# A graph attention block on one core: block counts moved from VectorE to ScalarE, projection ahead of the bias rows, edge rows fetched a stage earlier

## The diff under test

- Node stage: Wk, Wv, Wq and the two vectors of the norm have a semaphore of their own (`w_in`); the weights are scaled from it, and the bias rows are multiplied after the first group's projection. The row-shaped biases count on `row_in`, and their use on `rows_done`.
- Block batches 3 and 4 are counted by ScalarE: Sign of (threshold - destination) with an accumulated sum, 20 instructions of 208 elements (`tally`), up to five to a group from group 15 on. VectorE turns the sums into pointers in `tallied`. `SORT` goes from 21 to 23, and the steps behind it too.
- POOL takes the residual additions from group 17 on, before from 22.
- `we3`'s clearing and its four loads, and the edge rows of windows 0 and 1, are in the node stage. `meta` shares memory with `blk`.
- Window stage: W1's bias matmuls and the scaling of the weights stand in slot 1, before ahead of slot 0.

```diff
-        WPREP = 2 * KC + 5
-        ADDS = 22
+        ADDS = 17
+        TALLY = 3
...
         COMPARE = [w + 5 for w in INDEX]
-        SORT = COMPARE[-1] + 2
+        TALLIED = {}
+        for n in range(TALLY * BATCH, COLS):
+            TALLIED.setdefault(max(COMPARE[n // BATCH], COMPARE[TALLY] + (n - TALLY * BATCH) // 3), []).append(n)
+        SORT = max(TALLIED) + 2
...
@@ sync
+            we3, part = keep["we3"], TURN - ROW
+            sp.wait_ge(we_zero, 1)
+            sp.dma_start(we3[0:ED, 0, 0:DH], t["We"]).then_inc(keep["we_in"], 16)
...
@@ gpsimd
             power(0)
-            pool.wait_ge(wprep, WPREP)
+            pool.wait_ge(rows_done, 5)
...
                 if w >= ADDS:
                     residuals(w)
+            pool.wait_ge(table_done, 6)
+            for v in range(2):
+                pool.indirect_dma_start(keep["edge"][v][:, 0:CAP[v], :].rearrange("p c n -> p (c n)"), None,
+                                        t["edges"][:, :],
+                                        bass.IndirectOffsetOnAxis(ap=keep["ptr"][:, v:v + 1].bitcast(U32), axis=0)
+                                        ).then_inc(keep["edge_in"][v], 16)
@@ scalar
+            def tally(j):
+                b, i = j // BATCH, j % BATCH
+                if i == 0:
+                    act.wait_ge(blk_in[b % DBB], 16 * BATCH * (b // DBB + 1))
+                if j > TALLY * BATCH:
+                    act.wait_ge(tally_done, j - TALLY * BATCH)
+                nc.scalar.activation(around[:], blk[b % DBB][:, i], ACT.Sign, bias=thr[:, j:j + 1], scale=-1.0,
+                                     accum_out=inside[:, j:j + 1]).then_inc(tally_done, 1)
...
                 for j in range(min(SIGNS + MORE * w, COLS), min(SIGNS + MORE * w + MORE, COLS)):
                     sign(j)
+                for j in TALLIED.get(w, ()):
+                    tally(j)
@@ tensor
-            pe.wait_ge(ident_done, 2)
-            pe.wait_ge(wprep, WPREP)
...
             for n in range(NW + 1):
                 if n < NW:
                     turn(n)
+                if n == 1:
+                    pe.wait_ge(wprep, KC)
                 if n:
                     project(n - 1)
+                if n == 1:
+                    bias_rows()
@@ vector
+            def tallied():
+                s = slice(TALLY * BATCH, COLS)
+                dve.wait_ge(tally_done, COLS - TALLY * BATCH)
+                nc.vector.scalar_tensor_tensor(out=inside[:, s], in0=twice[:, s], scalar=float(BLK), in1=inside[:, s],
+                                               op0=ALU.mult, op1=ALU.add).then_inc(found, 1)
+                dve.wait_ge(found, 2 * TALLY + 1)
+                nc.vector.tensor_scalar(ptr[:, s], inside[:, s], 0.5, 0.5 * BLK, ALU.mult, ALU.add).then_inc(found, 1)
...
-            dve.wait_ge(w_in, 13 * 16)
+            dve.wait_ge(w_in, 5 * 16)
+            for c in range(KC):
+                nc.vector.tensor_scalar(wn[:, c], wraw[:, c], lng[:, c:c + 1], None, ALU.mult).then_inc(wprep, 1)
+            shifts(0)
...
-                    if w == COMPARE[b]:
+                    if b < TALLY and w == COMPARE[b]:
                         compare(b)
-                    if w == COMPARE[b] + 1:
+                    if b < TALLY and w == COMPARE[b] + 1:
                         count(b)
                 if w == SORT:
+                    tallied()
                     degrees()
@@ window stage, gpsimd
-            edges(0)
             nodes(0)
-            edges(1)
             nodes(1)
@@ window stage, tensor (the same move on scalar and vector)
-            pe.wait_ge(w_in, 10 * 16)
-            for f in range(FC):
...
-            pe.wait_ge(wprep, WPREP)
             for w in range(LAST):
...
                 if len(todo) > 1:
                     turn(todo[1])
+                if w == 1:
+                    first_bias()
+                    pe.wait_ge(wprep, WPREP)
                 if inside(w - 1):
                     attention_out(w - 1)
```

More of the change, by code:

```diff
@@ L58 @@
 SLOTS = 54
+EDB = 3
 INFLIGHT = GS
@@ L150, in node_stage @@
         blk_no = sb("blk_no", [P, COLS], I32)
-        blk = [sb(f"blk{i}", [P, BATCH, BLK], I32) for i in range(DBB)]
+        shared = sb("shared", [P, max(DBB * BATCH * BLK, NW * META * NW)])
+        blk = [shared[:, i * BATCH * BLK:(i + 1) * BATCH * BLK].bitcast(I32).rearrange("p (i n) -> p i n", i=BATCH)
+               for i in range(DBB)]
         less = sb("less", [P, BATCH, BLK])
+        around = sb("around", [P, BLK])
         inside = sb("inside", [P, COLS])
@@ L168, in node_stage @@
         spot = sb("spot", [P, NW, P])
-        meta = sb("meta", [P, NW, META, NW])
+        meta = shared[:, 0:NW * META * NW].rearrange("p (j m w) -> p j m w", j=NW, m=META)
         most, diag = sb("most", [NW, 1]), sb("diag", [NW, NW])
@@ L178, in node_stage @@
         psum_a, psum_b = ps("n_pa", [P, 512]), ps("n_pb", [P, 512])
-        w_in, heads_in = sem("w_in"), sem("heads_in")
+        w_in, row_in, heads_in = sem("w_in"), sem("row_in"), sem("heads_in")
         x_in = [sem(f"x_in{i}") for i in range(XB)]
@@ L186, in node_stage @@
         wide_done, wprep, bias_ps = sem("wide_done"), sem("wprep"), sem("bias_ps")
+        rows_done, we_zero = sem("rows_done"), sem("we_zero")
+        tally_done = sem("tally_done")
         node_done, thr_done, sign_done, idx_done = sem("node_done"), sem("thr_done"), sem("sign_done"), sem("idx_done")
@@ L229, in _ @@
                              t[name].rearrange("(c p) n -> p c n", p=P)).then_inc(w_in, 16)
[L230 to L233, removed]
             with nc.allow_non_contiguous_dma(reason="256 numbers, once"):
@@ L236, in _ @@
                 sp.dma_start(lnb[:], t["ln1_b"].rearrange("(c p) -> p c", p=P)).then_inc(w_in, 16)
+            for n, name in enumerate(("bk", "bv", "bq")):
+                sp.dma_start(brow[:, n * D:(n + 1) * D],
+                             t[name].rearrange("(a n) -> a n", a=1).broadcast_to([P, D])).then_inc(row_in, 16)
+            sp.dma_start(be[:], t["be"].rearrange("(a n) -> a n", a=1).broadcast_to([P, DH])).then_inc(row_in, 16)
             for n, (name, by) in enumerate((("bo", "alpha"), ("b2", "beta"))):
                 sp.dma_start(later[:, n], t[name].rearrange("(a n) -> a n", a=1).broadcast_to([P, D])
-                             ).then_inc(w_in, 16)
+                             ).then_inc(row_in, 16)
                 sp.dma_start(ab[:, n:n + 1], t[by].rearrange("(a n) -> a n", a=1).broadcast_to([P, 1])
-                             ).then_inc(w_in, 16)
+                             ).then_inc(row_in, 16)
             load_x(1)
             load_x(2)
+            we3, part = keep["we3"], TURN - ROW
+            sp.wait_ge(we_zero, 1)
+            sp.dma_start(we3[0:ED, 0, 0:DH], t["We"]).then_inc(keep["we_in"], 16)
+            sp.dma_start(we3[ROW:TURN, 0, DH:2 * DH], t["We"][0:part, :]).then_inc(keep["we_in"], 16)
+            sp.dma_start(we3[0:ED - part, 1, DH:2 * DH], t["We"][part:ED, :]).then_inc(keep["we_in"], 16)
+            sp.dma_start(we3[ROW - part:ROW - part + ED, 1, 2 * DH:3 * DH], t["We"]).then_inc(keep["we_in"], 16)
             for w in range(NW):
@@ L284, in find @@
                     pool.wait_ge(idx_done, 2 * b + 2)
-                    if b >= DBB:
+                    if DBB <= b < DBB + TALLY:
                         pool.wait_ge(less_done, b - DBB + 1)
+                    assert b < DBB + TALLY
                 pool.indirect_dma_start(blk[b % DBB][:, i, :], None, t["dst"][:, :],
@@ L358, in _, with bias_rows @@
                     sign(j)
+                for j in TALLIED.get(w, ()):
+                    tally(j)
         @block.tensor
         def _(pe):
[L363 to L370, removed]
+            def bias_rows():
+                pe.wait_ge(wide_done, KC + 1)
+                for c in range(KC):
+                    pe.matmul(psum_a[:, 0:512], lnb_wide[:, c], wraw[:, c, 0:512], start=c == 0, stop=c == KC - 1)
+                for c in range(KC):
+                    last = pe.matmul(psum_b[:, 0:D], lnb_wide[:, c], wraw[:, c, 512:512 + D],
+                                     start=c == 0, stop=c == KC - 1)
+                last.then_inc(bias_ps, 1)
             pe.wait_ge(ident_done, 2)
-            pe.wait_ge(wprep, WPREP)
             def turn(w):
@@ L510, in count @@
                                                op0=ALU.mult, op1=ALU.add).then_inc(found, 1)
+            def tallied():
[5 more added lines that the diff above has]
+                nc.vector.tensor_scalar(ptr[:, s], inside[:, s], 0.5, 0.5 * BLK, ALU.mult, ALU.add).then_inc(found, 1)
             def degrees():
-                dve.wait_ge(found, 2 * NB)
+                dve.wait_ge(found, 2 * TALLY + 2)
                 nc.vector.tensor_tensor(deg[:], ptr[:, 1:COLS], ptr[:, 0:NW], ALU.subtract).then_inc(sort_done, 1)
@@ L639, in _ @@
```

(52 more changed lines are left out.)

## The program it belongs to

```python
# N = 6250 nodes, E = 106250 edges sorted by dst, D = 256, H = 8, DH = 32, ED = 64, FF = 1024
def gnn(x, edge_features, edge_weights, edge_index, ...):
    xn = layernorm(x, ln1_g, ln1_b)
    q, k, v = ((xn @ W + b).reshape(n, H, DH) for W, b in ((Wq, bq), (Wk, bk), (Wv, bv)))
    ep = edge_features @ We + be
    scores = einsum('ehd,ehd->eh', q[dst], k[src] + ep[:, None, :]) * DH ** -0.5 * edge_weights[:, None]
    attn = softmax of scores over the edges of one dst
    out = segment_sum(attn[:, :, None] * v[src], dst).reshape(n, D) @ Wo + bo
    x = x + alpha * out
    ff = gelu(layernorm(x, ln2_g, ln2_b) @ W1 + b1) @ W2 + b2
    return x + beta * ff

def reference(x, src, dst, edge_attr_64, edge_weight, ...):
    x = x + gnn(layernorm(x), edge_attr_64, edge_weight, (src, dst), ...)
    return x + layernorm(x) @ ffn_weight.T + ffn_bias
```

## Baseline

| | |
|---|---|
| median of 3 runs | 1649.6 us (1649.39 to 1649.81) |
| profiled execution | 1645.6 us, its span 1643.8 us |
| busy over the span | TensorE 82%, VectorE 83%, ScalarE 36%, POOL 69% |
| node stage | to about 243.9 us |
| groups of the node stage | 3.6 us apart near 30 us, 4.6 us near 185 us, 2.8 us near 230 us |
| one `sign`, 512 wide | 0.72 us, with its 0.19 us read of the sum a step of 0.85 us |
| one `compare`, one `count` | 2.33 us, 2.31 us |
| one addition of `residuals` | 0.42 us on VectorE, 0.72 us on POOL |
| scaling of W1, Wo, W2 on ScalarE | 2.19 + 0.71 + 1.99 us |
| last POOL gathers | near 1560 us |

### Its profile

One profiled execution on the slowest core, in us unless ns is written; L12 is line 12 of the kernel. 1 busy time (PEld: TensorE's weight loads), 2 busy tenths in 40 slices (PEclk: granted clock), 3 DMA queues, 4 the chain that ended last, 5 costly groups with the idle time before them and its releaser, 6 DMA issues. The chain is left out here.

```text
span 1643.8 us, 21456 instructions
## 1 busy us (share of the span) xinstructions
PE 1355.9 (82%) x7371; PEld 1119.9 (68%) x7371; DVE 1364.8 (83%) x1799; ACT 589.6 (36%) x1353; POOL 1130.5 (69%) x1284
## 2 busy tenths in 40 slices
PE   4676873667988889888888888988988999999985
PEld 2343643556877767777777777877777787877874
DVE  4778642899999999989898989898898899888851
ACT  7732221121323323333333333333433434344442
POOL 3864347757777777777777777777777777777611
PEclk9988995778999999999999999999999999999997
DMA  5764349757777777777777777776776777676500
GB/s 179 239 226 149 145 179 310 229 162 222 220 230 217 215 221 219 216 219 215 218 218 222 211 218 212 218 223 205 218 219 205 215 219 213 208 208 205 163 7 14
DMA packets 110971, 330.78 MB, mean 201 GB/s; under 512 B 21934, under 2 KB 31151, under 8 KB 110735
## 3 DMA queue, kind: packets, MB, share of 16 engines
q0 software_dynamic: 83744, 286.48, 57.7%
q1 hardware_dynamic: 27118, 42.92, 7.3%
HBM read 290.79 MB, written 38.54 MB: 200 GB/s over the span
## 5 line engine op out<-in xcount | busy, mean ns | idle before, releaser
L870 POOL DMA_INDIRECT ring<-kv_table,edge x863 | 822.2, 953 | 272.8 <-issue 259.8
L944 PE MATMUL m_agg<-ring,ident 128*128 128x256 f32 x1726 | 417.7, 391 | 34.2 <-DVE ring L1238 33.9
L944 PEld LDWEIGHTS m_agg<-ring,ident 128*128 128x128 f32 x1726 | 324.3, 195 | 79.7 <-DVE ring L1238 39.6
L1176 DVE TENSOR_TENSOR ring<-ring,m_ep 128x1536 f32<-128x1536 f32 (+3 forms) x165 | 253.9, 1539 | 62.0 <-DMA ring<-kv_table,edge 58.2
L1188 DVE TENSOR_TENSOR ring<-ring,m_x 128x1536 f32<-128x1536 f32 (+3 forms) x165 | 255.5, 1549 | 15.1 <-ACT m_x L1083 4.9
L1196 DVE TENSOR_REDUCE score<-ring 128x48 f32<-128x1536 f32 (+3 forms) x165 | 255.4, 1548 | 8.9
L1238 DVE TENSOR_TENSOR ring<-ring,m_x 128x1536 f32<-128x1536 f32 (+3 forms) x158 | 240.9, 1535 | 3.6 <-ACT m_x L1083 3.6
L997 PE MATMUL m_v<-w,hT 128*128 128x256 f32 x784 | 188.5, 395 | 50.7 <-DVE o_out L1313 50.7
L934 PE MATMUL m_ep<-we,efT 99*128 99x96 f32 (+3 forms) x1184 | 169.1, 284 | 52.5 <-ACT efT L1066 38.2
L997 PEld LDWEIGHTS m_v<-w,hT 128*128 128x128 f32 x784 | 149.9, 196 | 79.7 <-DVE o_out L1313 60.0
L934 PEld LDWEIGHTS m_ep<-we,efT 99*128 99x128 f32 (+2 forms) x1184 | 154.8, 200 | 69.4 <-ACT efT L1066 52.5
(11 more groups left out here) (164 smaller groups left out, 1613.8 us busy)
## 6 DMA issues: line engine op xcount, KB each, us to landing
node_table<-nt SPq DMA_DIRECT2D x49, 384.0 KB, 3.0
ring<-kv_table,edge POOLq DMA_INDIRECT x863, 3.7
kv_table<-kv SPq DMA_DIRECT2D x49, 256.0 KB, 2.6
x<-in_x SPq DMA_DIRECT2D x7, 896.0 KB, 6.5
w<-in_W SPq DMA_DIRECT2D x2, 1024.0 KB
blk<-in_dst,blk_no POOLq DMA_INDIRECT x50, 4.0
edge<-in_edges,ptr_i POOLq DMA_INDIRECT x49, 5.0
nd<-node_table,nid POOLq DMA_INDIRECT x49, 5.1
```

The source lines that it names most:

```text
L870: pool.indirect_dma_start(ring[:, PLACE[g] + i, :], None, t["kv"][:, :], bass.IndirectOffsetOnAxis(ap=edge[v % EDB][:, s0 + i, ED + 1:ROW] ...
L944: m = pe.matmul(p_agg[:, 0:D], ident[:], ring[:, PLACE[g] + i, D:2 * D], start=s0 + i == 0, stop=s0 + i == CAP[v] - 1)
L1176: nc.vector.tensor_tensor(a, a, p_ep[g % 2][:, 0:k * DH].rearrange("p (k d) -> p k d", d=DH).unsqueeze(2).broadcast_to([P, k, H, DH]), ALU.add
```

## A guess before measuring

The prediction took POOL's gathers to set the pace to about 1560 us; window stage 8, node-stage start 2 and counts with additions 2.5 sum to 12.5 us off 1649.6, so 1637 us, range 1626 to 1646.

## On the chip

Run time went up by 0.95%.

The changed kernel takes 1664.65 us (median of four, 1663.27 to 1669.34), the kernel before on the same chip 1649.7 us; the ratio is 1.0095, its 95% interval 1.0077 to 1.0112. I forecast 1637 us in a range of 1626 to 1646.

What follows compares the result with a forecast made beforehand.

Steps and rivals of the forecast that it cites:

- The two edge gathers: Head of the window stage: with these and their landing gone, the first gather comes about 2.5 us sooner.
- half of VectorE's 12.2 us stand comes back: Window stage, slot one: half the stand behind W1 bias matmuls returns, as matmuls and 4.9 us scaling still precede projection.
- VectorE reaches the weighing that frees the ring 8 us sooner: Window stage, against its start: some 8 us, taking in 2.5 us of head and about 5.5 us of ring wait.
- the 5.5 us that I took from the ring wait: Window stage: about 5.5 us expected off POOL's 10.4 us wait for ring slots near 345 us.
- The start of the node stage: Node stage, first key/value row at 27.1 us: projection ahead of the bias takes 2 us from it.
- The block counts on ScalarE: Node stage: compares and counts (9.3 us) and additions (3.8 us) leave VectorE; 2.5 us counted, since block rows still bind.
- The five pairs of additions: Node stage: additions leaving VectorE, put at 3.8 us, within the 2.5 us gain.
- The strongest case that the forecast made against itself: Node stage: twenty tallies ahead of ScalarE's norms add 17 us, 5 us saved elsewhere: 1661 us; slower overall given 0.04.
- the bound of 0.85: Node stage, ScalarE: each tally takes at most a 512-wide sign's 0.85 us.
- The sum: Whole kernel: 8 + 2 + 2.5 = 12.5 us off 1649.6, giving 1637.1 us.

## Review

### Why the prediction was wrong

**What held.** The forecast took the window stage to go at POOL's pace, and POOL's gathers bound the kernel: 260 us of issue between them before and after, and what stops POOL reaches the end. The two edge gathers left the head of the window stage and the first key/value gather came 2.6 us sooner after its start, against 2.5 forecast.

**The step that failed: half of VectorE's 12.2 us stand comes back once the W1 bias and the scaling of W1, Wo and W2 are moved into slot 1, and VectorE reaches the weighing that frees the ring 8 us sooner.** In the changed kernel it reached it 7.2 us later, 114.3 us after the stage's start instead of 107.1. I put 4.9 us of scaling behind the bias matmuls and did not ask what stands ahead of the scaling in ScalarE's order. There stand the masks of window 3, whose edge rows POOL asks for only at 310 us, three chunks before it gathers for that window. Before, ScalarE waited for such rows too, 9.7 us ending at 314.2 us, and that cost little: a chunk's input copy stood behind it, TensorE stood 8.9 us for that copy, and VectorE waited 1.7 us for a projection a little later. With the scaling behind it, the wait of 23.9 us became TensorE's (22.8 us), VectorE's (24.7 us) and, some 45 us on, POOL's: 19.8 us for ring slots instead of 10.4. **This is the main cause of the measured outcome.** With the scaling alone put ahead of those masks, the kernel went from 1.0095 to 1.0019 times the time of before, about 12.5 us, VectorE's stand from 24.7 to 6.7 us and the ring wait to 9.9 us. With the whole W1 preparation back ahead of slot 0 the ratio was 1.0030. The mean granted clock of TensorE does not explain the step: 0.934 in the changed kernel's profile, 0.935 with the scaling ahead of the masks.

**The size of the gain was wrong too.** Even with the scaling ahead of the masks, the window stage and the rest took 1397.1 us against 1399.9 before: the 2.6 us of the head are in it, and hardly anything of the 5.5 us that I took from the ring wait. VectorE still waited 6.7 us for TensorE's output projection and then 5.5 and 2.4 us for two chunks' projections; the input copy of the first stands behind the same masks. So VectorE reached the end of slot 1 about 3.4 us sooner after the stage's start (97.8 us instead of 101.2), not 8. I had also read the 12.2 us stand as the 7.0 us of W1 bias matmuls, while some 5 us of it were TensorE's wait for the stage's weights to land. With that work ahead of slot 0 again, and only We and the first edge rows loaded earlier, the stand was 6.2 us: earlier loads alone halve it.

**The start of the node stage: 2 us gained was forecast, 2.3 us lost were measured.** I saw that the weights came sooner but not that the bias rows, put behind two transposes and the first projection, are what the first addition waits for. The first projection's wide matmuls took 3.63 us, those of the next group 1.88. With the bias rows first they took the same two times, and the granted clock stood at 0.50, the lower level, during the first and at 1.00 during the second; in the changed kernel's rows it is 1.00 in both. With the bias rows first again the first row came at 24.8 us, instead of 29.4 (27.1 before). It did not show in the end: 1.0075 times the time of before, with an interval that overlaps with the change's. The gain was gone by the last group.

**The block counts on ScalarE: 2.5 us gained was forecast.** The five pairs of additions in it were put at 3.8 us; at 0.42 us each they are 4.2, which changes nothing here. The strongest case that the forecast made against itself was that the twenty tallies on ScalarE add 17 us and give 1661 us. The wait did move there: ScalarE stood 15.8 us for the block rows, and VectorE 13.1 us instead of 3.3. One tally took a step of 0.6 us, not the bound of 0.85. But the next groups then came 2.8 us apart, and of a lag of 15.2 us at group 15 only 4.9 us were left at the last. With VectorE counting again and everything else changed the ratio was 1.0092, so the tallies are not the main cause of the loss. The 1661 us of that case lie near the measured time, but the time came from elsewhere.

**The sum.** Node stage +5.3 us in the profiled executions where -4.5 was forecast; window stage +13.6 us where -8 was forecast. Together that is 4 us more than the 15.0 us between the medians, since the profiled execution of the kernel before lay 4.1 us under its median. Of the second figure the last gather shows 11.3 us: 9.4 us of longer ring wait and 5.6 us of longer gather behind it, less the 2.6 us of the head and about 1 us elsewhere; 2.3 us more come behind the last gather. How the node stage's 5.3 us divide stays open. The late start and the counts, undone one at a time, each moved the last group's row by under 2 us. The changed kernel and the two in which only the window stage was altered have the same node stage and ended it at 249.2, 251.2 and 253.1 us, a spread of 3.9 us, so one profile of each hardly shows an effect of 5.3. Undoing both, and the additions on POOL from group 17, were not tried.

### What to carry to other kernels

Before work that others wait for is moved into an engine's stream, look at what stands ahead of it in that stream and what each of those instructions waits for. A wait that costs little now, because little stands behind it, can cost its full length once something urgent does; here that was 23.9 us for a transfer not yet asked for. And where one engine sets the pace, price a change by how much sooner the instruction runs that this engine waits for, by the stage's own clock, and not by the idle time that disappears.

### What the runs showed of the hardware that I had not expected

The gather that ends the long ring wait spans 7.24, 7.24 and 7.23 us in the three kernels whose wait was 19.8 to 20.2 us (the changed one, and those with the counts back on VectorE or the bias rows first), against 1.62 us in the kernel before, and 1.63 us in each of the two with the wait near 10 us; an ordinary one takes 0.95. In the changed kernel it starts at 368.42 us, 0.9 us into a run of five VectorE multiplications of ring rows with exponentials that lie in SBUF (367.49 to 374.84 us), and ends 0.8 us behind it. The Trainium skill, SBUF — State Buffer, Who interferes with whom, says that a VectorE instruction with two SBUF inputs contends with a GpSimd instruction that reads SBUF, but infers that such instructions leave the generation of DMA descriptors alone. In the window stage of all six kernels no gather above 1.25 us stands anywhere but beside this run of multiplications, so the place agrees with contention and speaks against that inference; that contention is the cause was not tested. The size isn't explained by it: with the scaling ahead of the masks the gathers inside the same kind of run (360.76 to 368.1 us) took 1.63, 1.36 and 1.36 us. Why it is one long block after a 20 us wait and three short ones after a 10 us wait was not tested.
